# Per-pair node features on both halves of the partitions in a four-layer graph kernel

## The chip, the cores and the metric

The kernel runs on the 8 cores of one Trainium2 chip, the same program on each core, with other graphs. The metric is the device time of the slowest core in microseconds (us). A core has five engines that run side by side and wait for each other through semaphores: PE (TensorE, matrix products), DVE (VectorE), ACT (ScalarE), POOL (GpSimd) and SP (here only issuing transfers). SBUF is the on-chip memory with 128 partitions; PSUM holds the results of PE in banks of 512 float32 columns per partition.

## What is computed

The reference takes 32 graphs of 256 nodes with 128 channels, a weighted adjacency matrix for each, and applies four layers, each with a residual and a layer norm. The fourth is the one that matters here:

```python
h = relu(bn(conv1d(x, conv1_w)));  h = bn(conv1d(h, conv2_w, pad=8))      # 17 taps
x_conv = relu(h + x)
s = x @ w_se.T + b_se                                                     # w_se: 3 x 128
dist = sq[:, :, None] + sq[:, None, :] - 2.0 * einsum('bnd,bmd->bnm', s, s)   # sq = sum(s*s)
A = exp(-dist) * adj
x_nmp = A @ relu(x @ w_msg.T + b_msg)
out = GRU-like gates of (x_conv, x_nmp) and x
```

The distances are a product of features: for every node a "right" vector (s², s, 1 and the like, 9 numbers: 3 kinds by 3 dimensions) and a "left" vector (1, -2s, s²). PE multiplies in a rounded float32 format (fp32r), so each vector is used as high part plus low part: the contraction runs over three groups, high by high, low by high and high by low.

## The kernel before

Each core has four graphs, as two pairs, `a` (k = 0) and `b` (k = 1). A pair's 512 columns are the 256 nodes of its graph 0 and then those of graph 1. The order of the work on every engine is written out by hand: each engine's block defines small steps and then lists calls such as `space(a)`, `features(a, "right")`. An engine works strictly in this order; a step that waits holds back all steps behind it in the list. Pair `b` runs some way behind pair `a` and fills its gaps.

The steps around the features of a pair p, in order of data:

- `space` (PE, L1167, through the helper `split`, L1018): three products of 512 columns into PSUM bank 3: high weights by high x3, low weights by high x3, high weights by low x3. The weight block SE holds `w_se` spread over rows by `spread` (L1376), in three groups of 32 rows (`GROUPS`, L43), 96 rows in all.
- `features(p, "right")` and `features(p, "left")` (ACT, L514): two ACTIVATEs each (L522), 96x512 from PSUM, with a scale and a bias per partition.
- `multiply_factors` (POOL, L358): one product of 96x512 for each side (L362).
- `high_features` (ACT, L527): two rounding copies of 96x512 into `feat_r` and `feat_l` (L529, L530).
- `low_features` (DVE, L827): on 32 of the rows of each, subtracts the high part from the full value (L831, 32x512, two instructions).
- `distances(p, g)` (PE, L1181): for graph g two products with 96 rows of contraction and 256 columns (L1187); then `nearness` (ACT, L536), `weigh_adj` (DVE, L834), `message_sums` (PE, L1232).

What lies beside them in the lists. On POOL, `multiply_factors(a, ...)` stands behind `low_weights(3)` to `low_weights(9)` (L313) and ahead of `rsqrt(2, b, 0)`, `rsqrt(2, b, 1)` (L340), `low_weights(10)` and `low_weights(11)`. On DVE the order is `split_odd(a)` (L809, L801), `residual2(b)` (L785), `differences(a)` (L816, L817, L820, L822, L801 twice), `statistics2(b, 0)`, `statistics2(b, 1)`, `norm2(b)` (L724), `base_xc(a)` (L850), `shift2(b)` (L716), `low_features(a)`, `low_x3(b)`, `weigh_adj(a, 0)`. On PE it is `conv_shared(a)`, `conv_even(a)` (waits for `diff0_parts`, the first of the two L801 of `differences(a)`), `conv_odd(a, 0, 4)`, `turn_x3(b)` (L1158, waits for ACT's `norm2(b)`, L483), `distances(a, 0)` (waits for `feat_low`), `conv_odd(a, 4, 8)`, `conv1(b)`, `distances(a, 1)`, `messages(b)`, `space(b)`, and so on to the gates of pair `b`. All convolution products have the line L1201, those of the gates L1244.

The split weights are cut into chunks of up to three blocks of 128 columns (`CHUNKS`, L71). Chunk 0 holds the blocks SE and C1; `high_weights(0)` (ACT, L570) and `low_weights(0)` (POOL, L313) work on it early in the kernel.

Of the kernel before, what the change touches and what calls it, by code (L numbers as in the profile page):

```python
# [10 lines left out]
ACT = mybir.ActivationFunctionType  # L11
F32 = mybir.dt.float32
F32R = mybir.dt.float32r
# [4 lines left out]
P = 128  # L18
# [5 lines left out]


VEC = ["prelu_a", "eps", "b1_lo", "b1_hi", "b_se", "bn1_g", "bn2_g", "bn1_b", "bn2_b", "bn1_m", "bn2_m", "bn1_v",
       "bn2_v", "right0_a", "right1_a", "left0_a", "left1_a", "right0_b", "right1_b", "left0_b", "left1_b"]
V = {name: i for i, name in enumerate(VEC)}
VEC_ROOM = 32

# [8 lines left out]
FACTORS = {"right0": ((1, 0), (1, 0), (0, 1)), "right1": ((0, 1), (1, 0), (0, 1)),  # L39
           "left0": ((-2, 0), (0, 1), (1, 0)), "left1": ((0, 1), (0, 1), (1, 0))}  # L40


GROUPS = (0, 32, 64)  # L43
FEATS = 96


W_FULL = {"w0": 0, "w1": 1, "w_att": 3, "w2": 4}
# [3 lines left out]
def adjacency_block_kernel(nc, x_adj_t, adj, mask, bias_rows, w_full, w_split, out):  # L51
    pairs, ch = x_adj_t.shape[0], P
    graphs, nodes = mask.shape
    blocks = 2 * nodes // P
    tiles = nodes // P
    cols = 2 * nodes
    half = nodes // 2
    split_in = w_split.shape[1] // P
    taps = split_in - 12
    pad = taps // 2  # L60
    last = half + pad - 1
    assert taps == 2 * pad + 1 and pad % 2 == 0 and ch == P and blocks == 4 and cols == 512 and pairs == 2

    SE, C1, WM, C2 = 0, 1, 2, 3
    HH, IH, C2_SUM = C2 + taps, C2 + taps + 3, split_in
    n_split = split_in + pad

# [13 lines left out]
    with ExitStack() as ctx:  # L83
# [5 lines left out]
        def sem(name):  # L89
            if name not in sems:  # L90
                sems[name] = ctx.enter_context(nc.semaphore(name))
            return sems[name]

        def block_of(t, k):
            return t[:, k * P:(k + 1) * P]
# [9 lines left out]

        def graph(g):
            return slice(g * nodes, (g + 1) * nodes)

        def graph_tiles(g):
            return slice(tiles * g, tiles * (g + 1))  # L110
# [3 lines left out]
        vec, w_all = w_vec[:, 0:VEC_ROOM], w_vec[:, VEC_ROOM:VEC_ROOM + FULL_BLOCKS * P]  # L114
# [3 lines left out]
        w_hi = sb("w_hi", [P, n_split * P], F32R)  # L118
        w_lo = sb("w_lo", [P, n_split * P], F32R)
# [12 lines left out]
        factor_bias = sb("factor_bias", [P, len(FACTORS)])  # L132

        class Pair:
# [3 lines left out]
            def __init__(self, k):  # L138
                self.k, self.n = k, k + 1

                def own(name, shape, dt=F32):
                    return sb(f"{name}_{k}", shape, dt)

                room = own("room", [P, 10 * cols])

                def slot(n, count=1):
                    return room[:, n * cols:(n + count) * cols]


                self.bank = ctx.enter_context(nc.psum_tensor(f"bank_{k}", [P, 4, 512], F32))  # L150
                self.both = own("both", [P, 2, tiles * (P + nodes)])
                self.x_in = self.both[:, :, 0:tiles * P]
                self.adjt = self.both[:, :, tiles * P:tiles * (P + nodes)].rearrange("p g (t n) -> p g t n", n=nodes)
                self.adj_self = own("adj_self", [P, blocks, P])
                self.adj = own("adj", [P, blocks, nodes])
                self.far = own("far", [P, 2, nodes])
                self.spare = own("spare", [P, 2, nodes])
                self.bn6 = own("bn6", [P, 4, blocks, 6])
                self.stats = own("stats", [P, 4, blocks, 2])
                self.var_eps = own("var_eps", [P, 4, blocks])  # L160
                self.rstd = own("rstd", [P, 4, blocks])
                self.shift = own("shift", [P, 4, blocks])

                self.u0, self.relu0, self.z0 = slot(0), slot(1), slot(2)
                self.x1 = rows_of(slot(3))

                self.u1, self.h1, self.z1 = slot(0), slot(4, 2).rearrange("p (j n) -> p j n", j=2), slot(1)
                self.x2 = rows_of(slot(2))

                self.x2t, self.q = slot(0), slot(4)  # L170
                self.expo = slot(6, 2).rearrange("p (k n) -> p k n", k=blocks)
                self.expo_t = slot(8, 2).rearrange("p (k n) -> p k n", k=blocks)
                self.row_max = own("row_max", [P, blocks])
                self.minus_max = own("minus_max", [P, blocks])
                self.row_sum = own("row_sum", [P, blocks])
                self.row_inv = own("row_inv", [P, blocks])
                self.z2 = slot(1)
                self.x3 = rows_of(self.far[:, :, :].rearrange("p g n -> p (g n)"))

                self.x3t = slot(0)  # L180
                self.x3h, self.x3l = own("x3h", [P, cols], F32R), own("x3l", [P, cols], F32R)
                self.hc = own("hc", [P, 2, half + pad, 2])

                self.diffs = [self.both[:, :, 0:half + pad],
                              self.spare[:, :, :].rearrange("p k c -> p (k c)")[:, 0:2 * (half + pad)]
                              .rearrange("p (g n) -> p g n", g=2)]
                self.conv_h = [own(f"conv_h{n}", [P, 2, half + pad], F32R) for n in range(3)]
                self.conv_l = [own(f"conv_l{n}", [P, 2, half + pad], F32R) for n in range(3)]
                self.factors = {name: slot(4 + n)[0:FEATS, :] for n, name in enumerate(FACTORS)}
                self.feat_r, self.feat_l = own("feat_r", [FEATS, cols], F32R), own("feat_l", [FEATS, cols], F32R)  # L190
                self.msg = rows_of(slot(2))
                self.near = self.adj
                self.nmh, self.nml = own("nmh", [P, cols], F32R), own("nml", [P, cols], F32R)
                self.xc_base, self.xc_pre, self.xc = slot(8), slot(9), slot(1)
                self.xch, self.xcl = own("xch", [P, cols], F32R), own("xcl", [P, cols], F32R)
                self.gates = slot(4, 2).rearrange("p (k c) -> p k c", k=blocks)
                self.gated, self.new = rows_of(slot(6)), rows_of(slot(7))
                self.x_share = rows_of(slot(8))
                self.y3, self.out = rows_of(slot(3)), rows_of(slot(2))
# [18 lines left out]
        def vcol(name):  # L218
            return vec[:, V[name]:V[name] + 1]
# [196 lines left out]
        def _(act):  # L416
# [97 lines left out]
            def features(p, side):  # L514

                if side == "right":
                    act.wait_ge(sem("s_ps"), p.n)
                    if p.k == 0:
                        act.wait_ge(sem("vectors"), 1)
                for name in (side + "0", side + "1"):  # L520
                    n = list(FACTORS).index(name)
                    op = act.activation(p.factors[name], p.bank[0:FEATS, 3, :], ACT.Identity,  # L522
                                        bias=factor_bias[0:FEATS, n:n + 1],
                                        scale=vec[0:FEATS, V[f"{name}_a"]:V[f"{name}_a"] + 1])
                op.then_inc(sem("factors"), 1)

            def high_features(p):  # L527
# [137 lines left out]
        def _(dve):  # L665
# [160 lines left out]

            def low_features(p):  # L827
                dve.wait_ge(sem("feat_high"), p.n)
                for part, full, at in ((p.feat_r, p.factors["right0"], GROUPS[1]), (p.feat_l, p.factors["left0"], GROUPS[2])):
                    rows = slice(at, at + 32)  # L830
                    op = dve.tensor_tensor(part[rows, :], full[rows, :], part[rows, :].bitcast(F32), ALU.subtract)  # L831
                op.then_inc(sem("feat_low"), 1)

            def weigh_adj(p, g):  # L834
# [175 lines left out]
        def _(pe):  # L1010
# [7 lines left out]
            def split(bank, w, high, low, start, stop, p, ready):  # L1018

                lo, hi = w * P, (w + 1) * P  # L1020
                pe.matmul(bank, w_hi[:, lo:hi], high, start=start, stop=False)
                pe.matmul(bank, w_lo[:, lo:hi], high, start=False, stop=False)
                pe.wait_ge(sem(ready), p.n)
                return pe.matmul(bank, w_hi[:, lo:hi], low, start=False, stop=stop)
# [140 lines left out]
                split(p.bank[:, 2, :], C1, p.x3h[:, :], p.x3l[:, :], True, True, p, "x3_parts").then_inc(sem("conv1"), 1)  # L1165

            def space(p):  # L1167
                split(p.bank[:, 3, :], SE, p.x3h[:, :], p.x3l[:, :], True, True, p, "x3_parts").then_inc(sem("s_ps"), 1)

            def messages(p):  # L1170
                add_bias(p.bank[:, 1, :], SMALL_BIAS["b_msg"], 1, blocks)
# [9 lines left out]
            def distances(p, g):  # L1181
                if g == 0:
                    pe.wait_ge(sem("feat_low"), p.n)
                    pe.wait_ge(sem("msg"), p.n)
                for t in range(tiles):
                    k = tiles * g + t
                    op = pe.matmul(p.bank[:, 1 + 2 * g, t * nodes:(t + 1) * nodes], p.feat_l[:, k * P:(k + 1) * P],  # L1187
                                   p.feat_r[:, graph(g)], start=True, stop=True, skip_group_check=True)
                op.then_inc(sem("dist"), 1)


# [251 lines left out]
```

## Time and profile before

| | us |
|---|---|
| median of 3 runs (range) | 108.21 (107.9 to 108.53) |
| the profiled execution, its own time | 107.76 |
| span of its slowest core (core 1), first to last instruction | 106.0 |
| spans of all 8 cores | 102.9 to 106.0 |
| busy on that core: PE, DVE, ACT, POOL | 85.4, 70.6, 50.1, 44.9 |

The time of the profiled execution is 1.76 us more than the span of its slowest core: start and end lie outside the span. A row of a timeline gives the start in us from the start of the span, the duration in us, the engine, the line, the operation with its tiles, and in brackets the idle time just before it with what ended it. The durations of PE are those of one product on its way through the array; several are in flight at a time, so the pace is read from start to start.

### The profile page before, as it was taken

Reading aid. Unit: us, or ns where it says so; the run is one execution under the profiler, and the core shown is the slowest. Engines: PE = TensorE matmul, PEld = TensorE weight load, DVE = VectorE, ACT = ScalarE, POOL = GpSimd, SP = SyncE. Lnnn points to the kernel's source line nnn. Section 1 sums busy time; section 2 is a strip of 40 time slices with the busy share of each in tenths; the row PEclk is TensorE's granted clock in tenths of the full one; section 3 lists DMA queues with packets and bytes.
Section 4 is the critical chain, followed back from the end, with each engine's and each line's share of the span. In section 5 each row is a group of like instructions: output and inputs, shape, how many; then the busy total and the mean of one; then the engine's idle time right before and its main releaser. Section 6 shows DMA issues by size and latency. Waiting matters only on the chain.

```text
span 106.0 us, 1482 instructions; the slowest of 8 cores (102.9 to 106.0 us)
## 1 busy us (share of the span) xinstructions
PE 85.4 (81%) x504; PEld 72.7 (69%) x504; DVE 70.6 (67%) x214; ACT 50.1 (47%) x110; POOL 44.9 (42%) x63
## 2 busy tenths in 40 slices
PE   1993966899869996887989697999999999999000
PEld 1962845638626965463979696999999999998000
DVE  5004698662960888986299999395920799689981
ACT  0406474126229891939995516599401405323300
POOL 7260037252299718299999195208000002020231
PEclk9999998558999999999999999999999999999995
DMA  3999998000000000000000000000000001001002
GB/s 25 292 258 286 329 340 313 28 0 6 0 3 0 0 3 0 0 3 0 6 0 0 0 0 0 0 6 0 0 0 0 0 0 37 21 0 46 3 13 86
DMA packets 2178, 5.57 MB, mean 53 GB/s; under 512 B 245, under 2 KB 1013, under 8 KB 2042
## 3 DMA queue, kind: packets, MB, share of 16 engines
q1 hardware_dynamic: 2016, 5.37, 17.0%
q10 hardware_dynamic: 154, 0.10, 0.4%
q8 instruction: 4, 0.07, 0.3%
q14 instruction: 4, 0.03, 0.1%
HBM read 4.95 MB, written 0.52 MB: 52 GB/s over the span
## 4 chain that ended last, share of the span: by engine, by line
PE 41%; DVE 30%; ACT 9%; DMA 6%; issue 6%; POOL 5%; POOLq 1%; DVEq 0%
PE bank L1201 10%; PE bank L1244 9%; DMA bias_in<-in_bias_rows 6%; POOL rstd L340 4%; PE bank L1101 4%; PE bank L1090 4%; DVE bn L703 3%; DVE shift L716 3%; PE bank L1029 3%; PE bank L1015 2%; DVE room L785 2%; PE bank L1081 2%; DVE stats L707 2%; ACT room L465 2%; ACT room L483 2%
## 5 line engine op out<-in xcount | busy, mean ns | idle before, releaser
L340 POOL TENSOR_TENSOR rstd<-var_eps,minus_half 128x2 f32<-128x2 f32 x12 | 8.7, 729 | 22.7 <-DVE var_eps L710 22.6
L1201 PE MATMUL bank<-conv_h,w_hi 128*128 128x256 f32 x52 | 15.1, 290 | 1.2 <-DVE conv_l L801 1.2
L1201 PE MATMUL bank<-conv_l,w_hi 128*128 128x256 f32 x52 | 14.7, 283 | 0.0
L1201 PE MATMUL bank<-conv_h,w_lo 128*128 128x256 f32 x52 | 14.7, 283 | 0.0
L346 POOL TENSOR_TENSOR rstd<-var_eps,minus_half 128x2 f32<-128x2 f32 (+1 forms) x5 | 3.2, 640 | 26.0 <-DVE var_eps L909 26.0
L313 POOL TENSOR_TENSOR w_lo<-w_raw,w_hi 128x384 fp32r<-128x384 f32 (+1 forms) x13 | 12.2, 965 | 1.2 <-ACT w_hi L570 1.2
L1201 PEld LDWEIGHTS bank<-conv_h,w_hi 128*128 128x128 f32 x52 | 9.8, 189 | 1.6 <-DVE conv_l L801 1.6
L1201 PEld LDWEIGHTS bank<-conv_h,w_lo 128*128 128x128 f32 x52 | 9.9, 190 | 0.0
L1201 PEld LDWEIGHTS bank<-conv_l,w_hi 128*128 128x128 f32 x52 | 9.8, 189 | 0.0
L1015 PE MATMUL bank<-bias_hl,ones 128*128 128x512 f32 x14 | 6.0, 430 | 1.8 <-DVE bias_hl L693 1.8
L362 POOL TENSOR_TENSOR room<-room 96x512 f32<-96x512 f32 x4 | 5.3, 1330 | 4.9 <-ACT room L522 4.8
L716 DVE SCALAR_TENSOR_TENSOR shift<-stats,rstd 128x2 f32<-128x2 f32 x6 | 6.0, 993 | 2.0 <-POOL rstd L340 2.0
L483 ACT ACTIVATE room<-room,shift,rstd 128x128 f32<-128x128 f32 x8 | 3.5, 487 | 6.5 <-DVE shift L716 6.5
L538 ACT ACTIVATE adj<-bank 128x512 f32<-128x512 f32 x4 | 2.4, 599 | 8.9 <-PE bank L1187 8.9
L1090 PE MATMUL bank<-room,w_vec 128*128 128x512 f32 x8 | 5.8, 859 | 0.9 <-ACT room L446 0.9
L570 ACT ACTIVATE w_hi<-w_raw 128x384 fp32r<-128x384 f32 (+1 forms) x13 | 6.1, 495 | 0.0
L703 DVE BATCH_NORM_STATS2 bn<-room 128x6 f32<-128x128 f32 x24 | 5.8, 283 | 0.2
L693 DVE TENSOR_TENSOR bias_hl<-bias_in,bias_hl 64x384 fp32r<-64x384 f32 (+1 forms) x2 | 1.2, 622 | 6.8 <-ACT bias_hl L430 6.8
L522 ACT ACTIVATE room<-bank,factor_bias,w_vec 96x512 f32<-96x512 f32 x8 | 5.6, 780 | 0.1
L768 DVE CUSTOM_DVE_ANT_0 room<-bank,adj 128x256 f32<-128x256 f32 x8 | 3.1, 417 | 3.8 <-PE bank L1131 3.8
L1081 PE MATMUL bank<-adj_self,room 128*128 128x128 f32 x16 | 3.7, 326 | 2.1 <-DVE room L724 1.4
L882 DVE SCALAR_TENSOR_TENSOR room<-room,far 128x256 f32<-128x256 f32 (+1 forms) x5 | 1.8, 366 | 5.2 <-ACT room L554 5.2
(147 smaller groups left out, 242.0 us busy)
## 6 DMA issues: line engine op xcount, KB each, us to landing
both<-in_x_adj_t SPq DMA_DIRECT2D x4, 384.0 KB, 6.0
w_raw<-in_w_split SPq DMA_DIRECT2D x1, 1280.0 KB, 14.1
adj<-in_adj SPq DMA_DIRECT2D x2, 512.0 KB, 11.1
w_raw<-in_w_split SPq DMA_DIRECT2D x1, 576.0 KB, 14.9
out_x<-room SPq DMA_DIRECT2D x3, 128.0 KB, 1.7
w_vec<-in_w_full SPq DMA_DIRECT2D x1, 320.0 KB, 8.5
out_x<-room SPq DMA_DIRECT2D x2, 64.0 KB, 1.6
w_vec<-in_w_full ACTq DMA_DIRECT2D x1, 80.0 KB, 3.9
```

Source lines behind the costliest of these rows:

```text
L313: pool.tensor_tensor(w_lo[:, lo * P:hi * P], w_raw[:, lo * P:hi * P], w_hi[:, lo * P:hi * P].bitcast(F32), ALU.subtract).then_inc(sem("w_p ...
L340: pool.tensor_tensor(p.rstd[:, n, graph_tiles(g)], p.var_eps[:, n, graph_tiles(g)], minus_half[:, 0:tiles], ALU.pow).then_inc(sem(f"rstd{n ...
L483: act.activation(dst[:, i, :], block_of(z, i), ACT.Identity, bias=p.shift[:, n, i:i + 1], scale=p.rstd[:, n, i:i + 1]).then_inc(sem(name), 1)
L522: op = act.activation(p.factors[name], p.bank[0:FEATS, 3, :], ACT.Identity, bias=factor_bias[0:FEATS, n:n + 1], scale=vec[0:FEATS, V[f"{na ...
L570: act.activation(w_hi[:, lo * P:hi * P], w_raw[:, lo * P:hi * P], ACT.Copy).then_inc(sem("w_high"), 1)
L703: op = dve.bn_stats(p.bn6[:, n, i, :], block_of(z, i))
L716: dve.scalar_tensor_tensor(out=p.shift[:, n, tiles:blocks], in0=p.stats[:, n, tiles:blocks, 0], scalar=-1.0, in1=p.rstd[:, n, tiles:blocks ...
L1015: pe.matmul(out, ones[:, :], row.broadcast_to([P, repeat, count * P]), start=True, stop=False, skip_group_check=True)
L1081: op = pe.matmul(p.bank[:, 2 * g, c * P:(c + 1) * P], p.x1[:, k, :], weights, start=(t == 0 and c == 0), stop=(t == tiles - 1), skip_group ...
L1090: pe.matmul(p.bank[:, 3 - 3 * j, :], w_at("w1", j), p.u1, start=True, stop=True).then_inc(sem("h1_ps"), 1)
L1201: op = pe.matmul(out.rearrange("p (g n) -> p g n", g=2), block_of(wp, w), part[which][:, :, k:k + half], start=(at == 0 and n == 0), stop= ...
L1244: op = pe.matmul(out, block_of(part, k), wp[:, w * P:(w + 3) * P], start=False, stop=False, skip_group_check=True)
```

## The change

- The features of graph 0 of a pair now lie on partitions 0 to 63 and those of graph 1 on partitions 64 to 127 (`HALF`), in 256 columns instead of 512. Each half has its three groups at 0, 21 and 42.
- `space` has two weight blocks (SE and SE + 1), one for each graph, zero outside their half; six products of 256 columns take the place of three of 512, all added up in the same 256 columns of the bank.
- `features`, `multiply_factors` and `high_features` work on 128x256 instead of 96x512.
- `low_features` is one `scalar_tensor_tensor` of 128x256 for each side: high part times a column that is -1 on the rows of the low group and 0 elsewhere, plus the full value, rounded to fp32r. Before it was a subtraction on 32 rows of 512 columns.
- `distances` contracts 64 rows of the half of its graph, where it contracted 96.
- The split weights have one more block: chunk 0 has three blocks instead of two, and the first transfer of `w_split` is 64 KB longer. The two new columns fit in the room that `vecs` had.

```diff
-GROUPS = (0, 32, 64)
-FEATS = 96
+GROUPS = (0, 21, 42)
+HALF = 64
...
-    SE, C1, WM, C2 = 0, 1, 2, 3
+    SE, C1, WM, C2 = 0, 2, 3, 4
...
-                self.factors = {name: slot(4 + n)[0:FEATS, :] for n, name in enumerate(FACTORS)}
-                self.feat_r, self.feat_l = own("feat_r", [FEATS, cols], F32R), own("feat_l", [FEATS, cols], F32R)
+                self.factors = {name: slot(4 + n)[:, 0:nodes] for n, name in enumerate(FACTORS)}
+                self.feat_r, self.feat_l = own("feat_r", [P, nodes], F32R), own("feat_l", [P, nodes], F32R)
...
-                    op = act.activation(p.factors[name], p.bank[0:FEATS, 3, :], ACT.Identity,
-                                        bias=factor_bias[0:FEATS, n:n + 1],
-                                        scale=vec[0:FEATS, V[f"{name}_a"]:V[f"{name}_a"] + 1])
+                    op = act.activation(p.factors[name], p.bank[:, 3, 0:nodes], ACT.Identity,
+                                        bias=factor_bias[:, n:n + 1], scale=vcol(f"{name}_a"))
...
-                for part, full, at in ((p.feat_r, p.factors["right0"], GROUPS[1]), (p.feat_l, p.factors["left0"], GROUPS[2])):
-                    rows = slice(at, at + 32)
-                    op = dve.tensor_tensor(part[rows, :], full[rows, :], part[rows, :].bitcast(F32), ALU.subtract)
+                for part, side in ((p.feat_r, "right"), (p.feat_l, "left")):
+                    op = dve.scalar_tensor_tensor(out=part[:, :], in0=part[:, :].bitcast(F32), scalar=vcol(f"{side}_low"),
+                                                  in1=p.factors[f"{side}0"], op0=ALU.mult, op1=ALU.add)
...
             def space(p):
-                split(p.bank[:, 3, :], SE, p.x3h[:, :], p.x3l[:, :], True, True, p, "x3_parts").then_inc(sem("s_ps"), 1)
+                weights = [(w_hi, p.x3h), (w_lo, p.x3h), (w_hi, p.x3l)]
+                for n, (wp, part) in enumerate(weights):
+                    if n == 2:
+                        pe.wait_ge(sem("x3_parts"), p.n)
+                    for g in range(2):
+                        op = pe.matmul(p.bank[:, 3, 0:nodes], block_of(wp, SE + g), part[:, graph(g)], start=(n + g == 0),
+                                       stop=(n + g == 3), skip_group_check=True)
+                op.then_inc(sem("s_ps"), 1)
...
-                    op = pe.matmul(p.bank[:, 1 + 2 * g, t * nodes:(t + 1) * nodes], p.feat_l[:, k * P:(k + 1) * P],
-                                   p.feat_r[:, graph(g)], start=True, stop=True, skip_group_check=True)
+                    op = pe.matmul(p.bank[:, 1 + 2 * g, t * nodes:(t + 1) * nodes], p.feat_l[half_of(g), t * P:(t + 1) * P],
+                                   p.feat_r[half_of(g), :], start=True, stop=True, skip_group_check=True)
```

## Rows read from the trace of the kernel before

**Rows 1.** The page: span, busy time, a weight load's row, the split weights' transfer.

```profile
span 106.0 us, 1482 instructions; the slowest of 8 cores (102.9 to 106.0 us)
PE 85.4 (81%) x504; PEld 72.7 (69%) x504; DVE 70.6 (67%) x214; ACT 50.1 (47%) x110; POOL 44.9 (42%) x63
L1201 PEld LDWEIGHTS bank<-conv_h,w_lo 128*128 128x128 f32 x52 | 9.9, 190 | 0.0
w_raw<-in_w_split SPq DMA_DIRECT2D x1, 1280.0 KB, 14.1
```

**Rows 2.** Busy time by stretch: stretch and length, PE, PEld, DVE, ACT, POOL, clock, DMA.

```profile
66.00:94.40 28.40, 28.40 (x189) 27.37 (x189) 18.36 (x45) 12.30 (x22) 4.15 (x4) 1.00 0.02 6
```

**Rows 3.** The chain of work that ended last: start, duration, engine and line.

```profile
57.08 1.44 DVE spare L817
...
63.27 1.46 DVE feat_r L831
64.74 0.69 DVE feat_l L831
...
65.98 1.44 PE bank L1201 x12
...
67.66 0.23 PE bank L1022
...
70.94 1.73 PE bank L1029 x8
```

**Rows 4.** The timeline of PE around its stalls before 66 us.

```profile
58.22 0.28 PE L1201 MATMUL bank<-conv_l,w_hi 128*128 128x256 f32 x1
59.35 0.38 PE L1201 MATMUL bank<-conv_h,w_hi 128*128 128x256 f32 x1 [0.86 <-DVE conv_l L801]
...
64.17 0.60 PE L1158 MATMUL bank<-ident,far 128*128 128x128 f32 x4
65.48 0.50 PE L1187 MATMUL bank<-feat_r,feat_l 96*128 96x256 f32 x2 [0.70 <-DVE feat_l L831]
```

**Rows 5.** The waits of PE from 46 to 96 us: total, times, longest.

```profile
PE bank L1201 <- DVE conv_l L801: 1.2, 2, 0.9
PE bank L1187 <- DVE feat_l L831: 0.7, 1, 0.7
```

**Rows 6.** The timeline of DVE: pair a's first difference, then two rows of the later stage.

```profile
55.90 1.18 DVE L816 TENSOR_TENSOR both<-hc 128x272 f32<-128x272 f32 x1
...
69.03 0.69 DVE L837 TENSOR_TENSOR adj<-adj,both 128x512 f32<-128x512 f32 x1 [1.57 <-ACT adj L538]
69.70 0.44 DVE L816 TENSOR_TENSOR both<-hc 128x272 f32<-128x272 f32 x1
```

**Rows 7.** The timeline of POOL from 49 to 65 us.

```profile
49.02 6.51 POOL L313 TENSOR_TENSOR w_lo<-w_raw,w_hi 128x256 fp32r<-128x256 f32 x7
55.50 1.28 POOL L362 TENSOR_TENSOR room<-room 96x512 f32<-96x512 f32 x1
56.74 1.48 POOL L362 TENSOR_TENSOR room<-room 96x512 f32<-96x512 f32 x1
...
62.21 1.98 POOL L313 TENSOR_TENSOR w_lo<-w_raw,w_hi 128x384 fp32r<-128x384 f32 x2
```

**Rows 8.** Groups by line and shape: count, busy us, mean ns of one.

```profile
L333 POOL TENSOR_TENSOR adj_self<-both,self_diag 128x256 f32<-128x256 f32 x4 | 2.8, 724 | 0.8 <-DMA both<-in_x_adj_t 0.8
L882 DVE SCALAR_TENSOR_TENSOR room<-room,far 128x256 f32<-128x256 f32 x3 | 1.3, 421 | 5.2 <-ACT room L554 5.2
```

**Rows 9.** The timeline of ACT: the features of pair a, norm2(b).

```profile
53.74 2.79 ACT L522 ACTIVATE room<-bank,factor_bias,w_vec 96x512 f32<-96x512 f32 x4
...
63.27 0.89 ACT L483 ACTIVATE far<-room,shift,rstd 128x128 f32<-128x128 f32 x2 [3.44 <-DVE shift L716]
```

**Rows 10.** The timelines of POOL and of DVE about chunk 0.

```profile
34.72 0.73 POOL L313 TENSOR_TENSOR w_lo<-w_raw,w_hi 128x256 fp32r<-128x256 f32 x1
...
35.71 0.72 DVE L773 TENSOR_SCALAR minus_max<-row_max 128x2 f32<-128x2 f32 x1
```

More of the change, by code:

```diff
@@ L26 @@
 VEC = ["prelu_a", "eps", "b1_lo", "b1_hi", "b_se", "bn1_g", "bn2_g", "bn1_b", "bn2_b", "bn1_m", "bn2_m", "bn1_v",
-       "bn2_v", "right0_a", "right1_a", "left0_a", "left1_a", "right0_b", "right1_b", "left0_b", "left1_b"]
+       "bn2_v", "right_low", "left_low", "right0_a", "right1_a", "left0_a", "left1_a", "right0_b", "right1_b", "left0_b", "left1_b"]
 V = {name: i for i, name in enumerate(VEC)}
@@ L58, in adjacency_block_kernel @@
     split_in = w_split.shape[1] // P
-    taps = split_in - 12
+    taps = split_in - 13
     pad = taps // 2
@@ L107, in graph, with half_of @@
             return slice(g * nodes, (g + 1) * nodes)
+        def half_of(g):
+            return slice(HALF * g, HALF * (g + 1))
         def graph_tiles(g):
@@ L1373, with spread @@
     dims = v["L3_gnn_w_se"].shape[0]
-    assert len(kinds) * dims <= 32
-    def spread(rows):
+    assert len(kinds) * dims <= GROUPS[1]
+    def spread(rows, graphs=(0, 1), groups=GROUPS):
         to = np.zeros((P,) + rows[0].shape[1:], f32)
-        for start in GROUPS:
-            for kind in kinds:
-                at = start + kind * dims
-                to[at:at + dims] = rows[kind]
+        for g in graphs:
+            for first in groups:
+                for kind in kinds:
+                    at = HALF * g + first + kind * dims
+                    to[at:at + dims] = rows[kind]
         return to
@@ L1391 @@
         "b1_lo": v["L1_gnn_b1"][:ch], "b1_hi": v["L1_gnn_b1"][ch:],
+        **{f"{side}_low": spread([np.full(dims, -1, f32)] * len(kinds), groups=(at,))
+           for side, at in (("right", GROUPS[1]), ("left", GROUPS[2]))},
         "b_se": spread([v["L3_gnn_b_se"]] * len(kinds)),
@@ L1406 @@
     taps = v["L3_gnn_conv2_w"].transpose(1, 2, 0).reshape(ch, -1)
-    w_se = spread([v["L3_gnn_w_se"]] * len(kinds)).T
+    w_se = [spread([v["L3_gnn_w_se"]] * len(kinds), graphs=(g,)).T for g in range(2)]
     vecs = np.zeros((ch, VEC_ROOM), f32)
@@ L1422 @@
         "w_full": np.concatenate([vecs, v["L0_gnn_W"], v["L1_gnn_W1"], v["L2_gnn_W"], w2], axis=1),
-        "w_split": np.concatenate([w_se, v["L3_gnn_conv1_w"][:, :, 0].T, v["L3_gnn_w_msg"].T, taps, w_hh, w_ih], axis=1),
+        "w_split": np.concatenate([*w_se, v["L3_gnn_conv1_w"][:, :, 0].T, v["L3_gnn_w_msg"].T, taps, w_hh, w_ih], axis=1),
     }
```

## Prediction, made before the changed kernel ran

> **What bounds the kernel now.** I read the page first: PE is busy for 81% of the span, DVE for 67% [rows 1]. These are averages, so the next view was the busy time by stretch. From 66.0 to 94.4 us PE is busy for 28.40 of 28.40 us, at a granted clock of 1.00, the upper of its two levels (2.4 GHz) [rows 2]. There nothing that ACT, POOL or DVE save is worth anything; only PE's own work counts, and the moment at which this block begins. Its start is in the chain of waits: the last items before PE takes over are DVE's two instructions of `low_features(a)`, at 63.27 (1.46 us) and 64.74 (0.69) [rows 3], and PE begins `distances(a, 0)` at 65.48 after 0.70 us idle for them [rows 4]. The list of PE's waits names one more stall shortly before: L1201 waited 1.2 us in two parts for the low parts of the convolution, the longer one 0.9 [rows 5], which the timeline puts at 59.35, ahead of `conv_even(a)` [rows 4]. So the stretch from 56 to 65.5 us is paced by DVE, and PE then works without a gap. The change touches both ends of this stretch.
>
> **Why DVE is slow there.** The first difference of pair a (L816) takes 1.18 us; the same instruction of pair b takes 0.44, with POOL idle [rows 6]. In pair a POOL runs `multiply_factors`: right from 55.50 to 56.78, left from 56.74 to 58.22 [rows 7]. L816 ends at 57.08, 0.30 after the first has ended, and L817 at 58.52, again 0.30 after the second has ended [rows 3, 7]. So each of these DVE instructions stands still until the POOL instruction ends that was running, and then needs 0.30. The left product in turn took 0.20 more than the right one (1.48 for 1.28), as it was held while L816 ran. The same happens at L831 for `feat_r`: it starts at 63.27, POOL's two `low_weights` end at 62.21 + 1.98 = 64.19, and it is done at 64.73, 0.54 later [rows 3, 7].
>
> **The change, part by part.**
>
> *POOL's products.* A POOL product of 128x256 takes 0.724 [rows 8], against 1.28. POOL begins the right one at 55.50 as before, since it comes from `low_weights` (49.02 + 6.51 = 55.53) [rows 7], and its input is there: half of ACT's four instructions from 53.74 is done by about 55.15 [rows 9], and the new ones are shorter. Right ends at 56.22, L816 at 56.22 + 0.30 = 56.52. Left, with the same hold of 0.20 to 0.24, ends near 57.15, and L817 0.30 later at 57.45 instead of 58.52. That is 1.07 us. Bounds: 2 x (1.28 - 0.724) = 1.11 above. Below, if POOL's hold grows by all of one DVE instruction, left ends 0.1 later, which leaves 0.97. I take 1.07.
>
> *Where this goes.* The first L801 of `differences(a)`, which releases `conv_even(a)`, moves from about 59.3 to 58.25. PE's product before the stall starts at 58.22, and the pace of L1201 is 1.44 / 12 = 0.12 [rows 3, 4], so PE could go on at 58.34. The stall goes, and PE is 59.35 - 58.34 = 1.01 earlier, or 1.1 with the slower restart. Next on PE is `turn_x3(b)` at 64.17 [rows 4]; it needs ACT's `norm2(b)`, 63.27 to 64.16 [rows 9], which hangs on DVE's `shift2(b)` in the same list and moves by the same 1.07, as POOL's `rsqrt` and `low_weights(10)` and `(11)` between do. So the transposes start at about 63.1.
>
> *low_features(a).* It starts at 63.27 - 1.07 = 62.20, still under `low_weights(11)`, which now ends at 63.12. A scalar_tensor_tensor of 128x256 with its inputs in SBUF takes 0.421 [rows 8], against 0.69 for `feat_l`. The first, under the wait, takes what was left after POOL's end: 0.54 less the same 0.26 for half the columns, 0.28. The second takes 0.42. Saving 0.26 + 0.27 = 0.53. Bounds: nothing, if the sign column made it as slow as before; 0.7, if the first slipped in between the two POOL instructions and the wait shrank. Taken 0.53, since the nearest row has operation, shape and place of operands in common. `distances(a, 0)` can then start at 65.48 - 1.07 - 0.53 = 63.88. PE would be there at 63.1 + 0.43 = 63.5, so 0.35 us of the stall stays. The gain at the start of the full block is 1.60; with the stall gone too it would be about 2.0, PE's ceiling.
>
> *space.* space(b) lies in the full block. Three products of 512 columns cost 3 x 0.23 = 0.70; six of 256 cost 6 x 0.12 = 0.72 [rows 3]. Cost 0.02 if weight loads stay hidden, as they do for L1201 (190 ns a load beside a pace of 120 ns [rows 1, 3]). space(a) stands before ACT's exponentials are turned, where PE waits anyway. No row has six loads for one result; bounds 0 and 6 x (0.19 - 0.12) = 0.42, if each load showed with all that it exceeds the pace. Taken 0.02.
>
> *distances.* Eight products of 256 columns before and after; the columns set the pace, not the rows of contraction. Taken 0. The trace has no product of 64 rows; what that might cost is the rival below. Below nothing: 8 x 0.12 = 0.96 would vanish if a half array let two run at once, but each pair of calls uses the same half, so I exclude it.
>
> *ACT.* `features` and `high_features` shrink for both pairs. ACT is not the last to arrive here: the chain comes into `low_features(a)` from DVE's own list, not from `high_features(a)`, and PE's list of waits has none for the features of pair b [rows 4]. Worth nothing.
>
> *Chunk 0.* The third block adds about 0.1 on ACT and 0.27 on POOL at 34.72 [rows 10]. DVE's L773 at 35.71 (0.72 for 128x2) already stands behind a POOL instruction; behind it DVE waits for PE's layer 1 anyway, which takes up most of 0.27; I allow 0.1. It may also fall between the two POOL instructions and gain. Taken 0, kept 0.1. The transfer of 64 KB more is 5% of 1280 KB in 14.1 us [rows 1], 0.7 us at most; POOL's first chunk of these weights comes only at 34.72.
>
> *Does the gain last?* From 65.5 on ACT and DVE are released by PE and move with it. The tightest point I find is `message_sums(a)` at 70.94 [rows 3]: its last input is DVE's L837, done at 69.72 [rows 6], 1.2 us before, and released by PE itself. The head of ACT's list gains a bit less than PE (`high_x3(b)`, then `high_weights(12)`, then `nearness(a, 0)`), some 1.1 to 1.3, which that slack covers.
>
> **Sum.** 1.07 + 0.53 - 0.02 = 1.58 us. On the profiled execution: 107.76 - 1.58 = 106.18. Its time is 0.45 under the median of the three runs; the same difference off the median gives 108.21 - 1.58 = 106.63.
>
> **Rivals.**
>
> (A) *The array has to empty at each change of its rows.* A product is 0.28 in flight and the next starts 0.12 after it [rows 3, 4], so 0.16 is given up each time the array runs dry. Four calls of `distances` make eight changes, one of them inside the remaining stall: 7 x 0.16 = 1.1 us. The gain is then 0.5, the time 107.7. For it: nothing in this trace uses half of the rows. Against it: the products of 96 rows, beside those of 128, cost nothing extra (two of them at the pace of 0.12).
> The Trainium skill, in "TensorEngine Tiling (Array Packing)", section "Key Properties", says that changing the tiling mode drains TensorE, while changing the tile within a mode doesn't; it lists 64 rows as a mode. By that rule the time would be that of (A); whether 64 rows of contraction enter the mode at all, no run here shows.
>
> (B) *Slower than before.* The same, but with the weight load no longer hidden either: 0.16 + 0.19 [rows 1] = 0.35 a change, 7 x 0.35 = 2.45 us. Against 1.58 that leaves 0.87 lost: 109.1. It decides from 1.58 / 7 = 0.23 us a change upwards. Against it: all other loads in this block, of every shape, stay beside the products.
>
> (C) *The start of the stretch doesn't move.* If POOL and DVE meet otherwise, for instance POOL's left product again gets in ahead and DVE waits for something else, only `low_features` pays: 0.53 gain, 107.7. It is also the case that the new products on POOL don't shrink as the row says. For it: 1.07 of 1.58 hang on who comes first. Against it: POOL's order is fixed, and both DVE instructions waited for exactly these two.
>
> (D) *Both stalls go entirely*: 2.0 gain, 106.2, if `feat_low` is 0.35 earlier than I reckon.
>
> **How the numbers follow.** Forecast 0.60 (106.3 to 107.0 with its own bounds and the scatter of the runs), A 0.13, B 0.06, C 0.10, D 0.11. Predicted is the likeliest, 106.6. The range runs from D less 0.3 of scatter, 105.9, to just past A and C, 107.8; it leaves out B and the upper parts of A and C. A measurement of this kernel can tell some 0.5% (0.54 us) from no change, so faster means under 107.67. Forecast and D are faster, and so are nearly half of A and C: 0.81. Within 0.5%: the rest of these, 0.12. Slower: B and a little for what I haven't seen, 0.07.
>
> **What the profile afterwards would show.** L362 at 0.72 each, the second near 0.95; L816 at about 0.55 and L817 at about 0.95 in pair a; no wait of L1201 near 59 us; `low_features` at about 1.2 and 0.42; a wait of L1187 of 0.3 or none; PE without a gap for some 28.9 us from its start near 63.9. Wrong in the first step (C): L817 still ends near 58.5. Wrong by A or B: in the full block the products behind each L1187 start more than 0.12 after it, and the block is longer by 1 to 2.5 us. Wrong altogether: a new wait of PE behind 66 us, or DVE waiting for POOL in a new place.

## The result, and the profile after

The changed kernel takes 107.11 us (median of 20 runs, 106.45 to 108.19), the kernel before 108.06 (median of 20). The ratio is 0.9945, with a 95% interval from 0.9922 to 0.9968: faster by about 0.6 us, not by the 1.58 that was forecast. A second measurement on another occasion (x8 below) gave 0.9919, 0.9891 to 0.9947. The profiled execution took 107.06 us. In some executions of every kernel here one die or the whole run is slower; medians are over all executions and ratios over the others alone, so a ratio isn't the quotient of two medians.

The spans of the eight cores scatter by 3 us, before and after, with the granted clock in the first 45 us (the page of after shows a slice at 5 tenths, the lower of its two levels). To see what the change does I therefore cut each core's span into stretches between fixed points of the work, and read them on all eight cores:

| stretch | before | after |
|---|---|---|
| front: ACT's `high_x3(a)` to PE's `distances(a, 0)` (median of 8 cores) | 17.21 | 15.56 |
| block: `distances(a, 0)` to ACT's first tanh of pair b | 28.89 | 30.25 |
| tail: from there to DVE's last instruction | 9.63 | 9.64 |

The block and the tail agree within 0.03 us over the cores of one run, and the front too, but for single cores (the last section says why). So the change gives 1.65 us in front of the block and takes 1.36 back inside it. The net of 0.29 is less than what was measured; that comes back below.

The page of after, first its head and then the row of POOL's products:

```profile
span 105.2 us, 1494 instructions; the slowest of 8 cores (102.2 to 105.2 us)
PE 85.8 (82%) x510; PEld 72.4 (69%) x510; DVE 68.8 (65%) x214; ACT 47.5 (45%) x110; POOL 43.1 (41%) x63
...
L365 POOL TENSOR_TENSOR room<-room 128x256 f32<-128x256 f32 x4 | 3.1, 788 | 4.6 <-ACT room L525 4.6
```

DVE, ACT and POOL have less to do than in [rows 1]; PE has not. The chain of waits of core 1 after, which answers to [rows 3]:

```profile
53.01 0.89 DVE spare L819
...
58.61 1.24 DVE feat_r L832
59.85 0.41 DVE feat_l L832
...
60.30 0.50 PE bank L1196 x2
60.80 1.65 PE bank L1210 x12
...
62.91 0.23 PE bank L1026
63.15 0.43 PE bank L1196 x2
63.58 0.43 PE bank L1017
64.01 0.89 PE bank L1186 x8
64.90 0.71 PE bank L1175 x6
```

Here the loss can be seen. The twelve convolution products behind the first call of `distances` (L1196) took 1.44 before and take 1.65 now. The second call takes 0.43, and the bias product behind it (L1017, 128x512) 0.43, where other 128x512 products take 0.23 (L1026, just above). Space's six products take 0.71, as reckoned. The busy time of the block, core 1 (stretch, length, then PE, PEld, DVE, ACT, POOL, clock), beside [rows 2]:

```profile
60.30:90.50 30.20, 30.20 (x193) 28.02 (x194) 18.51 (x44) 11.84 (x23) 3.16 (x4) 1.00 0.02 6
```

PE still shows no idle time, at the full clock: it is longer at the same work. The records of its products overlap, so an array that runs dry for a tenth of a us between two of them doesn't show as idle. The front, in the timelines of POOL and of DVE (beside [rows 6, 7]):

```profile
51.98 0.73 POOL L365 TENSOR_TENSOR room<-room 128x256 f32<-128x256 f32 x1
...
52.67 0.93 POOL L365 TENSOR_TENSOR room<-room 128x256 f32<-128x256 f32 x1
...
52.39 0.62 DVE L818 TENSOR_TENSOR both<-hc 128x272 f32<-128x272 f32 x1
52.93 0.96 DVE L819 TENSOR_TENSOR spare<-hc 128x270 f32<-128x270 f32 x1
...
58.53 1.31 DVE L832 SCALAR_TENSOR_TENSOR feat_r<-feat_r,w_vec,room 128x256 fp32r<-128x256 f32 x1
59.77 0.47 DVE L832 SCALAR_TENSOR_TENSOR feat_l<-feat_l,w_vec,room 128x256 fp32r<-128x256 f32 x1
```

The two POOL products take 0.73 and 0.93, the second again held by 0.20; the differences end 0.30 behind each of them (53.01 - 52.71, 53.89 - 53.60). Before, they took 1.18 and 1.52.

Last, PE around the third call, with its weight loads (PEld):

```profile
76.24 0.34 PE L1253 MATMUL bank<-w_lo,xch 128*128 128x384 f32 x1
76.41 0.33 PE L1253 MATMUL bank<-w_hi,xcl 128*128 128x384 f32 x1
76.68 0.38 PE L1196 MATMUL bank<-feat_r,feat_l 64*128 64x256 f32 x1
76.90 0.28 PE L1196 MATMUL bank<-feat_r,feat_l 64*128 64x256 f32 x1
77.11 0.38 PE L1210 MATMUL bank<-conv_h,w_hi 128*128 128x256 f32 x1
77.33 0.28 PE L1210 MATMUL bank<-conv_h,w_lo 128*128 128x256 f32 x1
...
76.68 0.29 PEld L1196 LDWEIGHTS bank<-feat_r,feat_l 64*128 64x128 f32 x2 [0.25 <-issue]
77.11 0.19 PEld L1210 LDWEIGHTS bank<-conv_h,w_hi 128*128 128x128 f32 x1
```

From start to start: 0.27 into the call, where L1253 has a pace of 0.17 (+0.10); 0.22 from its first product to its second, where 0.12 was usual (+0.10); 0.21 from there to the product behind the call (+0.09); 0.22 from that one to the next (+0.10). That is 0.39 us a call, half of it at each end. At both ends the new kind of product starts late, and the one behind it late once more. The second half of this is what PE shows after any stall: ahead of `conv_even(a)` before, a product of 0.38 starts at 59.35 [rows 4] and the next one at 59.57, 0.22 later. So at each change the array behaves as if it had stood empty.

The weight loads say the same. Those of the two products at the changes begin with the product itself (76.68, 77.11), where the others run one product ahead, and so did the one behind that stall of the kernel before (first the second product there, then the load):

```profile
59.57 0.28 PE L1201 MATMUL bank<-conv_h,w_lo 128*128 128x256 f32 x1
...
59.35 0.19 PEld L1201 LDWEIGHTS bank<-conv_h,w_hi 128*128 128x128 f32 x1 [1.06 <-DVE conv_l L801]
```

### The profile page after: what moved, and what is told of

Read it like the earlier page. It is cut to its first block, busy times and chain, and to the rows that moved or that the text cites. A ratio compares the mean times of both kernels' runs of the same rounds, so it can differ in the third digit from the quotient of the medians.

```text
span 105.2 us, 1494 instructions; the slowest of 8 cores (102.2 to 105.2 us)
## 1 busy us (share of the span) xinstructions
PE 85.8 (82%) x510; PEld 72.4 (69%) x510; DVE 68.8 (65%) x214; ACT 47.5 (45%) x110; POOL 43.1 (41%) x63
## 4 chain that ended last, share of the span: by engine, by line
DVE 34%; PE 34%; issue 9%; ACT 7%; DMA 7%; POOL 6%; POOLq 1%; DVEq 0%
PE bank L1210 11%; PE bank L1253 9%; DMA bias_in<-in_bias_rows 7%; POOL rstd L343 6%; DVE shift L718 4%; DVE bn L705 4%; PE bank L1031 3%; PE bank L1017 3%; DVE stats L709 2%; DVE room L787 2%; DVE room L734 2%; ACT room L468 2%; PE bank L1196 2%; PE bank L1062 2%; DVE var_eps L712 2%
## 5 line engine op out<-in xcount | busy, mean ns | idle before, releaser
L1017 PE MATMUL bank<-bias_hl,ones 128*128 128x512 f32 x14 | 6.4, 459 | 2.0 <-DVE bias_hl L695 2.0
L1046 PE MATMUL bank<-both 128*128 128x256 f32 x16 | 5.5, 487 | 0.3 <-DMA both<-in_x_adj_t 0.2
L325 POOL TENSOR_TENSOR adj<-adj,far 128x512 f32<-128x512 f32 x4 | 5.1, 1264 | 0.0
L365 POOL TENSOR_TENSOR room<-room 128x256 f32<-128x256 f32 x4 | 3.1, 788 | 4.6 <-ACT room L525 4.6
```

The costliest lines, as they stand in the source:

```text
L325: pool.tensor_tensor(at, at, p.far[:, g:g + 1, :].broadcast_to([P, tiles, nodes]), ALU.add)\
L1017: pe.matmul(out, ones[:, :], row.broadcast_to([P, repeat, count * P]), start=True, stop=False, skip_group_check=True)
L1046: op = pe.matmul(p.bank[:, 2 * g, 0:nodes], p.x_in[:, g, t * P:(t + 1) * P], p.adjt[:, g, t, :], start=(t == 0), stop=(t == tiles - 1))
```

## The experiments

Theory 1: 64 rows of contraction among products of 128 (or 96) rows cost PE at each change, whatever is computed. Theory 2: the block is longer for another reason in the change, such as space's six weight loads or the place of the features. The front has two theories of its own, in x5.

**x1_all_rows.** The changed kernel, contraction over all rows:

```diff
-    p.feat_l[half_of(g), t * P:(t + 1) * P], p.feat_r[half_of(g), :]
+    p.feat_l[:, t * P:(t + 1) * P], p.feat_r[:, :]
```

> The changed kernel, with the products of distances over all 128 rows instead of the 64 of their graph. This leaves out the separation of the two graphs (the distances of a pair's graphs are added up), so only the time is of use. I measure two stretches of each core: the front, from ACT's high_x3(a) to PE's distances(a, 0), 17.21 us before and 15.56 in the changed kernel; and the block, from distances(a, 0) to ACT's first tanh of pair b, 28.89 before and 30.25 in the changed kernel. Theory 1 (changing between 64 and 128 rows of contraction makes the array run dry): the block returns to 28.9, each distances call to 0.24 us with the next product 0.12 behind, time 1.3 to 1.4 us under the changed kernel's 107.1, so 105.7, ratio to before near 0.98. Theory 2 (the block is longer because of space's six weight loads or the features' new place in SBUF): the block stays at 30.2, time 107.1.

Measured: block 28.87, front 15.55; 105.94 us, ratio 0.981 (0.970 to 0.991). The chain of its core 2:

```profile
64.50 1.45 PE bank L1210 x12
...
66.65 0.23 PE bank L1196 x2
66.88 0.23 PE bank L1017
```

The rows alone are worth the whole 1.38 us of the block. Nothing else of the change costs PE anything that shows: 28.87 is even 0.02 under the block before.

**x2_before_64.** The kernel before, with 64 rows:

```diff
-    p.feat_l[:, k * P:(k + 1) * P], p.feat_r[:, graph(g)]
+    p.feat_l[0:64, k * P:(k + 1) * P], p.feat_r[0:64, graph(g)]
```

> The kernel before, with distances contracted over rows 0 to 63 instead of 0 to 95; this leaves out the third group (high by low), so the distances are less exact. Nothing else changes. Theory 1 (64 rows against 128 around them make the array run dry at each change): the block of 28.89 us grows by as much as in the changed kernel, to 30.2 to 30.3, the front stays 17.21, time 1.3 us over before, 109.4, ratio 1.012. Theory 2 (the cost belongs to something else in the change): block 28.9, time as before, ratio 1.000.

Measured: block 30.23, front 17.21; 109.83 us, ratio 1.013 (0.9995 to 1.027). The ratio, of few executions, just reaches 1; the block, at 30.22 or 30.23 on all eight cores, carries the finding. The chain of its core 3:

```profile
67.64 1.64 PE bank L1201 x12
...
69.97 0.43 PE bank L1187 x2
70.40 0.43 PE bank L1015
```

The same marks as in the changed kernel, in a kernel that has nothing else of the change. Theory 2 falls from both sides.

**x6_before_65.** The kernel before with `0:65` in the same place.

> The kernel before, with distances over rows 0 to 64, 65 rows; this leaves out most of the third group, so the distances are less exact. With 96 rows the block is 28.89 us, with 64 rows 30.23. If what counts is that the contraction fits in half of the array, 65 rows give 28.9. If what counts is how far it is from 128 rows or which rows are unused, the block lies at 30.2 or between.

Measured: block 28.88 or 28.89 on the eight cores of a single execution (the front is about 16.84 on four of them and 17.21 on the other four, which is ahead of the place at issue). In its chain (core 2) the call is back at 0.24 and the bias product at 0.23:

```profile
68.04 0.24 PE bank L1187 x2
68.28 0.23 PE bank L1015
```

One row more takes the loss away. So it isn't how many rows lie idle; 64 rows are treated in another way than 65. Fewer than 64 were not tried.

**x3_adjacent.** The changed kernel with the calls in pairs:

```diff
             distances(a, 0)
+            distances(a, 1)
...
-            distances(a, 1)
...
             distances(b, 0)
+            distances(b, 1)
...
-            distances(b, 1)
```

> The changed kernel with distances(a, 1) right behind distances(a, 0) in PE's list, and distances(b, 1) right behind distances(b, 0): four products of 64 rows in a row, on both halves of the rows, with four changes of the rows instead of eight. Theory 1a (the cost is per change between 64 and 128 rows, about 0.2 us each; a change of half within 64 rows costs nothing): two entries and two exits go, one of each per pair, block 30.25 - 0.8 = 29.4 to 29.5, ratio to before 0.987. Theory 1b (each half is a change of its own): block 30.0 to 30.25. Theory 1c (two halves run at once when they stand side by side): block 29.2 or less, two calls in less than 0.5 us. Theory 2 (no such cost): 30.25.

Measured: block 28.98, front 15.55; 105.52 us, ratio 0.979 (0.972 to 0.986). The block came out below the 29.4 of theory 1a and even below the 29.2 of 1c. The chain (core 1):

```profile
78.77 0.44 PE bank L1196 x4
79.20 1.64 PE bank L1210 x12
```

Four products on both halves take 0.44 us, as long as two took (0.43). Behind them the exit is paid as before (1.64 for 1.44). Its timeline shows why: two products begin together, and then the other two.

```profile
78.69 0.39 PE L1196 MATMUL bank<-feat_r,feat_l 64*128 64x256 f32 x2
...
78.92 0.28 PE L1196 MATMUL bank<-feat_r,feat_l 64*128 64x256 f32 x2
```

The next run tells what the same four cost on one half.

**x7_same_half.** x2 with the calls in pairs, so that all four products use rows 0 to 63.

> The kernel before with distances over rows 0 to 63 (the third group is left out, so the distances are less exact), and distances(p, 1) right behind distances(p, 0): four products of 64 rows in a row, all on the same half. It stands beside x3_adjacent, in which the four use both halves and take 0.44 us where two took 0.43. If two halves run at once there, these four take 0.24 longer than in x3_adjacent, about 0.67 us, and the block is 30.23 - 2 x 0.39 = 29.45. If the gain of x3_adjacent is that of fewer changes alone, four products take 0.44 here too and the block is 29.0.

Measured: block 29.44, on all eight cores of a single execution within 0.01. Its chain (core 5):

```profile
81.45 0.67 PE bank L1187 x4
82.12 1.63 PE bank L1201 x12
```

Four products on one half take 0.67, on two halves 0.44: 0.67 is the 0.43 of a lone call and two products more at 0.12, so the loss belongs to the changes and not to each product. Halving the number of changes saves 30.23 - 29.44 = 0.79, which is twice the 0.39 of a lone call; the rest of x3's gain, 29.44 - 28.98 = 0.46, is that products on different halves run at the same time: 0.23 for each of two pairs. In x3 they write to different banks; both halves into one bank was not tried.

**x4_zero_half.** The changed kernel, 128 rows with a zero half:

```diff
-    feat_l = own("feat_l", [P, nodes], F32R)
+    feat_l = own("feat_l", [P, cols], F32R)          # set to zero once by POOL at the start
...
-    act.activation(p.feat_l[:, :], p.factors["left0"], ACT.Copy)
+    for g in range(2):
+        act.activation(p.feat_l[half_of(g), graph(g)], p.factors["left0"][half_of(g), :], ACT.Copy)
...
+    for g in range(2):                               # DVE, in place of one instruction for the left side
+        at = p.feat_l[half_of(g), graph(g)]
+        dve.scalar_tensor_tensor(out=at, in0=at.bitcast(F32), ...).then_inc(sem("feat_low"), 1)
...
-    pe.matmul(..., p.feat_l[half_of(g), t * P:(t + 1) * P], p.feat_r[half_of(g), :], ...)
+    pe.matmul(..., p.feat_l[:, g * nodes + t * P:g * nodes + (t + 1) * P], p.feat_r[:, :], ...)
```

> The changed kernel with feat_l in two slots of 256 columns, one for each graph, in which the half of the other graph is zero (set once by POOL at the start). distances then contracts all 128 rows. high_features has one ACTIVATE more and low_features one scalar_tensor_tensor more; distances(p, 0) starts after the first two of DVE's three. Theory 1: block 28.9 as before the change, front 15.6 as in the changed kernel, since the third instruction (0.42 us) lies beside x3's transposes, where DVE waits 0.6 for ACT: gain over before 1.6 us, ratio 0.985. Rival: the third instruction delays low_x3(b) and the stretch behind it, then front or block is up to 0.4 longer; ratio 0.988 to 0.99. Theory 2 (the rows have nothing to do with it): block 30.25, ratio 0.995 or more.

Measured: block 28.87, front 15.54; 105.99 us, ratio 0.982 (0.972 to 0.991). The third DVE instruction lies where DVE had waited for ACT (core 0):

```profile
62.87 0.98 DVE L842 SCALAR_TENSOR_TENSOR feat_l<-feat_l,w_vec,room 64x256 fp32r<-64x256 f32 x2
63.89 0.69 DVE L810 TENSOR_TENSOR x3l<-bank,x3h 128x512 fp32r<-128x512 f32 x1
```

Its rival, a delay of `low_x3(b)` and all behind it, didn't come.

**x5_pool_wide.** The changed kernel, with POOL's products at their old width:

```diff
-    first, second = p.factors[side + "0"], p.factors[side + "1"]    # 128x256
+    first, second = p.wide[side + "0"], p.wide[side + "1"]          # the whole slots, 128x512
```

> The changed kernel, with POOL's multiply_factors over 512 columns instead of 256 (the upper 256 are old data that nobody reads); all else stays. It takes back one part of the front's gain. My theory: DVE's L818 and L819 stand still until POOL's product ends, so they end again near where they did, the front grows from 15.56 us by the 1.07 of my sum to 16.6 or 16.7, and time by as much over the changed kernel. Rival: the front's gain came from low_features and from ACT's shorter work; then the front stays near 15.6.

Measured: front 16.66, block 30.25; 109.05 us, ratio 1.012 (1.008 to 1.015). The timelines (core 4):

```profile
56.02 2.74 POOL L366 TENSOR_TENSOR room<-room 128x512 f32<-128x512 f32 x2
...
56.42 1.19 DVE L819 TENSOR_TENSOR both<-hc 128x272 f32<-128x272 f32 x1
57.53 1.52 DVE L820 TENSOR_TENSOR spare<-hc 128x270 f32<-128x270 f32 x1
```

Of the front's 1.65 us, 1.10 come from POOL's shorter products, through DVE instructions that have nothing to do with the features. They are back at 1.19 and 1.52. What is left, 0.55, is `low_features`: in the chain of this run its two instructions take 1.24 and 0.41, as in the changed kernel, for 1.46 and 0.69 before. With POOL's part taken out, the change is a loss.

**x8_changed_again.** The changed kernel, unedited.

> The changed kernel once more, beside the kernel before on the same chip, for its ratio. By the two stretches it gains 1.65 in the front and loses 1.36 in the block, 0.29 us in all, ratio 0.997; the first measurement gave 0.9945 with an interval from 0.9922 to 0.9968. If the rest is scatter of the clock before the front, this gives 0.995 to 0.999; if something else in the change helps ahead of the front, 0.994 or less again.

Measured: 107.16 us, ratio 0.9919 (0.9891 to 0.9947), front 15.55, block 30.25. This is the second case of the expectation, faster than the stretches say, as the first time. The spans of all cores in the executions that the ratio counts tell more. Their mean over the eight cores goes from 104.61 to 104.19 us, by 0.42, not far from the 0.29 of the stretches with the scatter of such a mean, 0.1. The slowest core, which sets the time, goes from 106.16 to 105.31, by 0.85. So about half of the measured gain is that the slowest core stands nearer to the others, 1.12 us over the mean for 1.55.

**x9_block_only.** The kernel before with only the second weight block:

```diff
-    taps = split_in - 12
+    taps = split_in - 13
...
-    SE, C1, WM, C2 = 0, 1, 2, 3
+    SE, C1, WM, C2 = 0, 2, 3, 4
...
-        "w_split": np.concatenate([w_se, ...
+        "w_split": np.concatenate([w_se, w_se, ...
```

> The kernel before with nothing of the change but the second weight block for space: it is loaded, split and carried in chunk 0 (three blocks instead of two), and not used. It tests the part of the measured gain that the two stretches don't hold (0.29 us by them, 0.6 and 0.9 measured). If the larger chunk 0 moves something ahead of the front for the better, the ratio is 0.994 to 0.997 here; if the rest is scatter of the clock ahead of the front, 1.000 within its interval. Front 17.21 and block 28.89 either way.

Measured: 107.94 us, ratio 0.9995 (0.9954 to 1.0035), front 17.21, block 28.89. So there is no sign that the larger chunk makes the difference between 0.29 and 0.6 to 0.9 us, though the interval would still hold most of it. How far the slowest core stands over the mean also scatters without any edit: it was 1.08 us in x3 and 1.51 in x10, the same kernel. In the changed kernel's own trace (core 1) the chunk does lengthen DVE's wait under POOL by 0.28 (it was 0.72 [rows 10]), with no loss that shows in the times:

```profile
32.20 1.00 DVE L775 TENSOR_SCALAR minus_max<-row_max 128x2 f32<-128x2 f32 x1
```

**x10_adjacent_again, x11_zero_half_again.** The two better versions, side by side on one chip.

> x3_adjacent once more, beside x11 on the same chip. By the stretches (15.55 and 28.98) it is 1.57 us under the kernel before, ratio 0.9855, and 0.11 us over x11, which the times won't tell apart; the first measurement gave 0.979, with an interval from 0.972 to 0.986. I expect 0.981 to 0.987.

> x4_zero_half once more. By the stretches (15.54 and 28.87) it is 1.69 us under the kernel before, ratio 0.9845; the first measurement gave 0.982, with an interval from 0.972 to 0.991. I expect 0.980 to 0.987.

Measured: 106.53 us, ratio 0.985 (0.979 to 0.991), and 105.79 us, ratio 0.9805 (0.975 to 0.986); block 28.98 and 28.88, front 15.55 for both. Both beat the kernel before. The changed kernel did not run beside them: against its ratio in x8, x11 lies clearly below and the interval of x10 just touches; by the stretches both are ahead of it, by 1.27 and 1.37 us. The zero half leads by 0.11 us, and the times don't contradict it.

| | front | block | ratio to before |
|---|---|---|---|
| before | 17.21 | 28.89 | 1 |
| changed (first, x8) | 15.56 | 30.25 | 0.9945, 0.9919 |
| x1 all rows | 15.55 | 28.87 | 0.981 |
| x2 before, 64 rows | 17.21 | 30.23 | 1.013 |
| x3, x10 calls in pairs | 15.55 | 28.98 | 0.979, 0.985 |
| x4, x11 zero half | 15.54 | 28.88 | 0.982, 0.9805 |
| x5 POOL wide | 16.66 | 30.25 | 1.012 |
| x6 before, 65 rows | 17.03 | 28.88 | |
| x7 before, pairs, one half | 17.21 | 29.44 | |

## Why the prediction was wrong

**POOL's products and the differences of DVE: right.** Reckoned 1.07, bounds 0.97 and 1.11. x5 gives 1.10. The row chosen (L333, 0.724) and the hold of 0.20 were both met (0.73, 0.93), so here the mechanism was right and not only the sum.

**low_features: right.** Reckoned 0.53; the front leaves 0.55 for it. In the chain the two went from 1.46 and 0.69 [rows 3] to 1.24 and 0.41, which is 0.22 and 0.28. The first ended 0.28 behind POOL's `low_weights`, as reckoned.

**The start of the block: right.** 1.60 reckoned, 1.65 measured. The stall of PE for `feat_l` is 0.12 to 0.17 us over the eight cores, for the 0.35 reckoned. The stall of 0.86 us ahead of `conv_even(a)` is gone; of the two entries of [rows 5] the list of PE's waits (core 1, total, times, longest) has one left:

```profile
PE bank L1210 <- DVE conv_l L803: 0.4, 1, 0.4
```

That is the wait ahead of `conv_shared(a)`, the smaller of the two parts of 1.2 us before [rows 5], which the change doesn't touch.

**space: right.** 0.72 reckoned for six products, 0.71 measured, and x1's block shows no cost.

**distances: the step that failed.** "Eight products of 256 columns before and after; the columns set the pace, not the rows of contraction. Taken 0." It cost 1.36 us. The argument was drawn from the products of 96 rows, which cost nothing, and was carried on to 64 rows, where no row of the trace stood. x6 shows that the bridge held down to 65 rows and not one further. This was rival (A), at 0.13; its mechanism was right, and its price was low: 0.16 for each of 7 changes, 1.1 us, where 1.36 / 7 = 0.19 was measured. The 0.16 was the part of a product that is in flight behind the next start; what the rows around 76.68 show is a start 0.09 to 0.10 late and a second product 0.10 late again. The weight load is not ahead of its product there, which rival (B) supposed, but that is so behind any stall, and a change costs 0.19, not the 0.35 of (B).

The sum also excluded that two products run at once, since the calls of one half stood alone. In the order of the changed kernel that held; x3 shows that the gain is there once the two halves stand side by side.

The Trainium skill says in "TensorEngine Tiling (Array Packing)", section "Key Properties", that a change of the tiling mode drains TensorE and that different tiles can run at the same time. This case agrees with both: a lone call of 64 rows costs 0.39 us more, with the marks of an empty array at each end, and four products take 0.44 us on two halves against 0.67 on one. The rule deserved more than 0.13, since nothing in the trace spoke against it at 64 rows.

**The range and the time.** The 107.11 lies in the stated range, 105.9 to 107.8, but only since the range was drawn wide enough to take in (A); it is no support for the forecast. (A) gave 107.7 and 0.5 us of gain, close to the 0.6 measured. By the stretches the gain is 0.29 us, while two measurements gave about 0.6 and 0.9 us. The front, block and tail don't hold the rest, so it must lie ahead of `high_x3(a)`, where the cores of any one run start the front up to 4 us apart and the granted clock falls at other places in each run. The mean over the cores (x8) fell by 0.42 only, so a good part is how far the slowest core stands from the others. Whether the change has a hand in that, or it is scatter, stays open; had the time come out at the 0.29 of the stretches, the forecast would have been further off still.

**(C) and (D)** didn't happen: the start of the stretch moved, and a little of the stall stayed.

## What to carry to other kernels

A row of the trace vouches for its own size: before a cost is taken as 0 because a like instruction costs nothing, ask whether the new size crosses a limit of the array, such as half of its rows. If a contraction fits in 64 rows and stands alone among full products, fill it up with zeros to more than 64 rows (28.88 us for the block in place of 30.25), or put such products side by side, on both halves and in different banks (28.98). A shorter instruction on POOL can be worth more to the DVE instructions that stand still beside it than to those that wait for its result.

## What the runs showed of the hardware

- A call of two products of 64 rows and 256 columns among full ones costs 0.39 us more than with 65, 96 or 128 rows: 0.20 at its entry and 0.19 at its exit, each time a late start and then a second product as late as behind a stall. The granted clock was 1.00 all along.
- Four products of 64 rows in a row take 0.67 us on one half and 0.44 on two halves into different banks; four of 128 rows would take 0.48 at the pace of 0.12 (an estimate). Packing the halves gained no more than it had to pay at the exit: block 28.98 for 28.87.
- Even a DVE instruction of 128x2 waits for a POOL instruction to end: 1.00 us under a `low_weights` of 384 columns, 0.72 when the one before it had 256, and 0.17 with POOL idle.
- Who comes first is settled within hundredths of a us, and it explains fronts that are 0.2 to 0.6 us shorter (14.94 for 15.55, 16.84 for 17.21) on 16 of the 104 cores traced. On these, POOL's `low_weights` began 0.06 us or more behind DVE's first copy in `split_odd(a)`, which then took 0.30 to 0.40; on all others it began no more than 0.02 behind it, and the copy took 1.14 to 1.18. Cores 1 and 2 of x3:

```profile
51.75 1.15 DVE L811 CAST conv_h<-hc 128x272 fp32r<-128x272 f32 x1 [1.59 <-ACT hc L514]
51.75 1.00 POOL L316 TENSOR_TENSOR w_lo<-w_raw,w_hi 128x384 fp32r<-128x384 f32 x1
...
51.71 0.31 DVE L811 CAST conv_h<-hc 128x272 fp32r<-128x272 f32 x1 [1.58 <-ACT hc L514]
51.78 1.10 POOL L316 TENSOR_TENSOR w_lo<-w_raw,w_hi 128x384 fp32r<-128x384 f32 x1
```
